# Router logits from raw rows with centred weights, a reordered softmax stage, and a gate store waited for later

### What is the reference?

```python
x = x + gnn0(layernorm(x)); x = x + ffn0(layernorm(x)); x = x + gnn1(layernorm(x)); x = x + ffn1(layernorm(x))

# gnn0, the softmax over the edges that enter a node
m = segment_max(score, tgt); ex = exp(score - m[tgt]); den = segment_sum(ex, tgt)
attn = ex / den[tgt]
# gnn1, its end
embed = leaky_relu(embed, 0.01)
embed = embed / maximum(norm(embed, axis=1), 1e-12)
# ffn1: xt is the layernorm of x (3125 x 256), E = 8 experts, two of them per token
logits = xt @ Wr + br
probs = softmax(logits); top_p, top_idx = top_k(probs, 2)
weights = top_p / top_p.sum(axis=-1, keepdims=True)
xn = (xt - mean(xt)) * rsqrt(var(xt) + 1e-5)        # a second layernorm, of the normalised rows
xe = xn * ln_g + ln_b
y = gelu(xe @ W1[e] + b1[e]) @ W2[e] + b2[e]        # weighed and added for the two experts
```

### What does the change do?

Four things. (1) The router's product takes x_sb itself instead of normalised rows: the mean over the 256 rows of the weights is subtracted from them once (centre_router), and the logits are scaled by the inverse deviation afterwards. The rows for the experts are made by one ScalarE pass from x_sb with the product of both deviations; three groups in this block, two in the next. The deviations and the choice of two experts are each done once for all 25 tiles. (2) Products with the unit matrix (keep_busy) stand between the router's turns, and four in the softmax stage. (3) In the softmax stage ScalarE makes carry_on before the exponents, and fetches the last five values after them. (4) SyncE no longer waits for the gates' store at the routing's end; GpSimd waits for it before its first gather that reads gates.

```diff
@@ softmax stage, ScalarE
-                for t in range(T):
-                    act.wait_ge(s_v0, t + 1)
-                    nc.scalar.activation(v_sb[:, t, :], psV[0:P, t % 2, 0:D], ACT.Copy).then_inc(s_v0e, 1)
-                (exponents)
+                fetch_values(range(EARLY_V))
                 act.wait_ge(s_cont, 1)
                 for t in range(T):
                     last = nc.scalar.activation(carry_on[:, t, :], iota_row[:], ACT.Abs, bias=away[:, t:t + 1])
                 last.then_inc(s_cont, 1)
                 act.wait_ge(s_cont, 2)
                 nc.scalar.activation(carry_on[:], carry_on[:], ACT.Relu, bias=ones[:, 0:1], scale=-1.0).then_inc(s_cont, 1)
+                (exponents)
+                fetch_values(range(EARLY_V, T))
@@ softmax stage, TensorE
                 for t in range(EARLY_V, T):
                     values(t)
+                keep_busy(psL[:, 128:256], 4)
@@ route, SyncE and ScalarE
-                    sp.wait_ge(s_gst, 16)
+                    if ahead:
+                        for i in range(OWN8, NG):
+                            own_norm(act, i)
@@ experts, GpSimd (first_experts alike, before load_base)
                     for b in range(3):
                         load_rows(b)
+                    pool.wait_ge(s_gates, 16)
                     for b in range(2):
                         load_gates(b)
@@ router's block, shared
+        OWN8 = 3
+        def own_norm(act, i):
+            act.wait_ge(s_dev8, 1)
+            for t in range(i * G, (i + 1) * G):
+                last = nc.scalar.activation(n_sb[:, t, :], x_sb[:, t, :], ACT.Identity, bias=shift8[:, t:t + 1],
+                                            scale=inv_dev2[:, 1, t:t + 1])
+            last.then_inc(s_own, 1)
@@ router's block, VectorE
+                def centre_router():
+                    v.wait_ge(s_wsum, 1)
+                    for k in range(KD):
+                        last = nc.vector.scalar_tensor_tensor(wrc[:, k, :], w_sum, -1.0 / D, wr[:, k, :], ALU.mult, ALU.add)
+                    last.then_inc(s_wrc, 1)
+                def deviations():
+                    flat = lambda a: a[:].rearrange("p a t -> p (a t)")
+                    link(nc.vector.tensor_scalar(var2[:, 0], x_mv[:, :, 1], LN_EPS, None, ALU.add))
+                    link(nc.vector.scalar_tensor_tensor(var2[:, 1], var2[:, 0], LN_EPS, x_mv[:, :, 1], ALU.mult, ALU.add))
+                    inverse_root(v, flat(inv_dev2), flat(var2), flat(root2))
+                    nc.vector.scalar_tensor_tensor(shift8[:], x_mv[:, :, 0], -1.0, inv_dev2[:, 1], ALU.mult, ALU.mult).then_inc(s_dev8, 1)
@@ the order of VectorE's work
                 lengths(tiles_of(one))
                 residual(0)
+                residual(1)
                 embedding(3)
                 leaky(3)
-                residual(1)
-                deviations(tiles_of(one))
+                moments(0)
+                moments(1)
                 lengths(tiles_of(two))
                 embedding(4)
                 leaky(4)
                 residual(2)
                 residual(3)
-                deviations(tiles_of(two))
                 lengths(tiles_of(three))
                 residual(4)
-                deviations(tiles_of(three))
-                own_deviations(slice(0, T))
+                for i in range(2, NG):
+                    moments(i)
+                deviations()
                 v.wait_ge(s_br, 16)
-                for n, part in enumerate(TOPS8):
-                    top_two(n, part)
+                top_two()
@@ router's block, ScalarE (its end)
-                (router_rows, fetch_rows, keep_logits, exponents, own_norm mixed, five groups)
+                for i in range(1, NG):
+                    fetch_rows(i)
+                    keep_logits(i - 1)
+                keep_logits(NG - 1)
+                exponents()
+                for i in range(OWN8):
+                    own_norm(act, i)
@@ router's block, TensorE
+                for k in range(KD):
+                    last = nc.tensor.matmul(w_sum, ones[:], wr[:, k, :], start=(k == 0), stop=(k == KD - 1))
+                last.then_inc(s_wsum, 1)
...
                 turn_rows(0)
                 turn_rows(1)
                 route_logits(0)
-                route_logits(1)
-                turn_rows(2)
-                turn_rows(3)
-                route_logits(2)
-                turn_rows(4)
-                route_logits(3)
-                route_logits(4)
+                pe.wait_ge(s_ef, 3 * NG)
+                for i in range(2, NG):
+                    keep_busy(idle_columns, 4)
+                    turn_rows(i)
+                    keep_busy(idle_columns, 3)
+                    route_logits(i - 1)
+                keep_busy(idle_columns, 3)
+                route_logits(NG - 1)
```

More of the change, by code:

```diff
@@ L185, in normalise, with keep_busy @@
             return last
+        def keep_busy(into, n):
+            for _ in range(n):
+                nc.tensor.matmul(into, ident[:], ident[:], start=True, stop=True)
         def turn_tiles(pe, psum, tiles):
@@ L1152, in _, with fetch_values @@
                 act.sem_inc(s_v0e, 2)
-                for t in range(T):
-                    act.wait_ge(s_v0, t + 1)
-                    nc.scalar.activation(v_sb[:, t, :], psV[0:P, t % 2, 0:D], ACT.Copy).then_inc(s_v0e, 1)
[L1156 to L1160, removed]
+                def fetch_values(tiles):
+                    for t in tiles:
+                        act.wait_ge(s_v0, t + 1)
+                        nc.scalar.activation(v_sb[:, t, :], psV[0:P, t % 2, 0:D], ACT.Copy).then_inc(s_v0e, 1)
+                fetch_values(range(EARLY_V))
                 act.wait_ge(s_cont, 1)
@@ L1166, in _ @@
                 nc.scalar.activation(carry_on[:], carry_on[:], ACT.Relu, bias=ones[:, 0:1], scale=-1.0).then_inc(s_cont, 1)
+                for h in range(H):
+                    act.wait_ge(s_m, h + 1)
+                    nc.scalar.activation(fmax[:, h, :], fmax[:, h, :], ACT.Exp).then_inc(s_ex, 1)
+                act.wait_ge(s_m, H + 1)
+                nc.scalar.activation(drop[:], drop[:], ACT.Exp).then_inc(s_ex, 1)
+                fetch_values(range(EARLY_V, T))
             @block.tensor
@@ L1289, in build @@
         s_base = [sem(f"residual{n}_stored") for n in range(2)]
-        def keep_busy(into, n):
-            for _ in range(n):
-                nc.tensor.matmul(into, ident[:], ident[:], start=True, stop=True)
         s_w2f = sem("first_w2_loaded")
@@ L1816, in _, with experts @@
                     link(nc.vector.tensor_copy(from_i[:, 0:n_blocks], goal[:]))
+            return s_gst
         FINISH_LINKS = 17
-        def experts(name, n_blocks, tok, s_tok, total, s_base, W1, W2, b2, own_w1):
+        def experts(name, n_blocks, s_gates, tok, s_tok, total, s_base, W1, W2, b2, own_w1):
             s_x0 = [sem(f"{name}_rows{n}") for n in range(2)]
@@ L2113, in _ @@
                             finish_rows(turns - 1, s)
-        route("r0", 1, NB0, U0, sems2, False)
+        s_gates0 = route("r0", 1, NB0, U0, sems2, False)
         for s in sems2:
@@ L2182, in _ @@
                     pool.wait_ge(s_base[0], 32 * NG + 16)
+                    pool.wait_ge(s_gates0, 16)
                     load_base(0)
@@ L2531, in build @@
         s_leaky = sem("leaky_done")
-        s_br, s_own, s_inv = sem("router_bias_loaded"), sem("own_norm_done"), sem("own_deviations_ready")
+        s_br, s_own = sem("router_bias_loaded"), sem("own_norm_done")
+        s_wsum, s_wrc = sem("router_weights_summed"), sem("router_weights_centred")
         prob8, work8, both8 = (sb(top, name, [P, T, X]) for name in ("prob8", "work8", "both8"))
@@ L2536, in build @@
         warm8 = sb(top, "warm8", [P, 1])
+        inv_dev2 = sb(top, "inv_dev2", [P, 2, T])
+        shift8 = sb(top, "shift8", [P, T])
         s_top8, s_dev8 = sem("exponents8"), sem("deviations8_ready")
@@ L2546, in build @@
             wr = sb(st, "wr", [128, KD, X])
+            wrc = sb(st, "wr_centred", [128, KD, X])
             bn = sb(st, "bn", [P, D])
@@ L2557, in build @@
             inv_len = sb(st, "inv_len", [P, T])
-            inv_dev = sb(st, "inv_dev", [P, T])
-            inv_own = sb(st, "inv_own", [P, T])
-            shift8 = sb(st, "shift8", [P, T])
+            var2 = sb(st, "var2", [P, 2, T])
+            root2 = sb(st, "root2", [P, 2, T])
             tS = [turned8(n) for n in range(2)]
@@ L2569, in build @@
             PARTS8 = ((0, 1), (2, 3), (4,))
-            TOPS8 = ((0, 1, 2), (3, 4))
+            w_sum = psO[:, 2, D:D + X]
+            idle_columns = psO[:, 2, D:D + 128]
             @block.sync
@@ L2647, in residual, with moments @@
                     link(last)
+                    v.sem_inc(s_n8, 1)
+                def moments(i):
                     for t in range(i * G, (i + 1) * G):
@@ L2653, in residual, with top_two @@
                     link(last)
[L2655 to L2668, removed]
```

(41 more changed lines are left out.)

### Where does the old version spend its time?

How to read it: one execution, slowest core, us unless ns; L and a number is a source line. 1 busy time by engine, 2 the same in 40 slices (tenths; PEclk the granted TensorE clock), 3 DMA queues, 4 the chain that set the end, 5 groups by cost and what they waited for, 6 DMA issues and landing times. The chain is left out here.

```text
span 2151.3 us, 40989 instructions
## 1 busy us (share of the span) xinstructions
PE 1805.1 (84%) x12824; PEld 1517.3 (71%) x12825; DVE 1293.7 (60%) x2708; ACT 931.5 (43%) x1837; POOL 1140.2 (53%) x1156
## 2 busy tenths in 40 slices
PE   5738888888875999799619999999778699999998
PEld 4626766666654877566418888788767589999998
DVE  7337987777768543346578889899738712222221
ACT  5426765555544244356352222222334634343333
POOL 2677777777760400046567777677540034444444
PEclk9958988777777899899859999999978699999999
DMA  3597665555556252567577866566650566666664
GB/s 95 152 200 200 173 165 156 156 158 153 159 139 162 60 176 77 146 182 224 166 210 243 263 215 226 195 231 222 233 152 25 175 203 190 207 188 187 193 198 120
DMA packets 201715, 375.00 MB, mean 174 GB/s; under 512 B 44411, under 2 KB 137626, under 8 KB 201471
## 3 DMA queue, kind: packets, MB, share of 16 engines
q1 hardware_dynamic: 136631, 221.38, 33.6%
q0 software_dynamic: 64176, 151.58, 26.4%
q10 hardware_dynamic: 792, 0.57, 0.1%
HBM read 270.14 MB, written 104.18 MB: 174 GB/s over the span
## 5 line engine op out<-in xcount | busy, mean ns | idle before, releaser
L832 POOL DMA_INDIRECT qr<-q_rows,src_t x415 | 396.3, 955 | 126.5 <-issue 125.5
L2378 PE MATMUL psP<-f_part,onehot 125*128 125x256 bf16 x3600 | 409.3, 275 | 27.0 <-DVE onehot L2404 26.9
L2358 POOL DMA_INDIRECT fr<-pair_rows,dst_i x372 | 355.1, 955 | 125.9 <-issue 110.6
L2378 PEld LDWEIGHTS psP<-f_part,onehot 125*128 125x128 bf16 x3600 | 353.5, 99 | 74.2 <-DVE onehot L2404 31.4
L930 PE MATMUL psK<-kp,oh_k 126*128 x1680 | 284.2, 329 | 77.7 <-DVE qr L1044 49.8
L930 PEld LDWEIGHTS psK<-kp,oh_k 126*128 126x128 bf16 x1680 | 188.6, 113 | 155.7 <-issue 84.7
L1959 ACT ACTIVATE m1hT<-m1psH,m1par 128x128 f32<-128x128 f32 x448 | 128.6, 370 | 252.0 <-PE m1psH L1979 252.0
L2416 DVE SCALAR_TENSOR_TENSOR psA<-psA,same,fr 128x256 f32<-128x256 f32 x420 | 206.1, 491 | 36.4 <-DVE psA L2416 14.7
L1979 PEld LDWEIGHTS m1psH<-m1xT,n_rows 128*128 128x128 f32 x1792 | 208.6, 192 | 3.7 <-DVE m1xT L2042 0.9
L1979 PE MATMUL m1psH<-m1xT,n_rows 128*128 128x128 f32 x1792 | 209.1, 275 | 0.7 <-DVE m1xT L2042 0.7
L2002 PE MATMUL m1psY<-w_all,m1hT 128*128 x896 | 204.3, 381 | 0.0
(11 more groups left out here) (509 smaller groups left out, 2834.1 us busy)
## 6 DMA issues: line engine op xcount, KB each, us to landing
n_rows<-in_L_ffn_W_dram SPq DMA_DIRECT2D x56, 1024.0 KB, 5.8
run_rows<-acc SPq DMA_DIRECT2D x84, 640.0 KB
loc<-locals_ SPq DMA_DIRECT2D x85, 157.5 KB
ea<-in_edge_attr_dram SPq DMA_DIRECT2D x84, 140.0 KB
w_first<-in_L_ffn_Wd_dram SPq DMA_DIRECT2D x8, 1024.0 KB, 11.6
w_all<-in_L_ffn_W_dram SPq DMA_DIRECT2D x8, 1024.0 KB, 10.7
m1b<-in_L_ffn_b_dram SPq DMA_DIRECT2D x56, 128.0 KB, 3.1
qr<-q_rows,src_t POOLq DMA_INDIRECT x420
```

Of the source, the lines that this page charges most:

```text
L832: nc.gpsimd.indirect_dma_start(out=qr[:, n % GQ, u, :], out_offset=None, in_=q_rows, in_offset=bass.IndirectOffsetOnAxis(ap=src_t[:, n, u: ...
L2358: nc.gpsimd.indirect_dma_start(out=fr[:, n % GI, u, :], out_offset=None, in_=f_rows, in_offset=bass.IndirectOffsetOnAxis(ap=f_at[:, n * G ...
L2378: last = nc.tensor.matmul(psP[:, k % 2, 0:D], onehot[:, k % 2, t, :], f_part[:, c, t, :], start=(t == 0 and c == 0), stop=(t == T - 1 and ...
```

### How fast was the old version?

| what | us |
|---|---|
| measured, median (lowest to highest) | 2151.56 (2143.99 to 2156.39) |
| the profiled execution's own time; its span | 2153.04; 2151.3 |
| softmax stage, end of VectorE's work | 709.6 |
| VectorE in the router's block: residual of a group, five rows of statistics, five of aggregates | 2.07, 1.73, 0.44 |
| VectorE: one step of an inverse root; one operation on 125x80, 125x120, 125x200 | 0.17 to 0.19; 0.24, 0.28, 0.37 |
| ScalarE in that block: five normalised tiles from x_sb | 2.57 |
| TensorE in that block, last turn and logits of two groups | 2.35 and 8.41, at a granted clock of 0.50 |
| products of the second graph layer end | 1648.3 |
| ScalarE: Abs of 25 tiles, then Relu, in the softmax stage | 7.38, 2.90 |

### Faster or slower?

Run time went down by 1.2%.

The kernel after the change takes 2123.7 us (median of 4 runs, 2115.51 to 2128.7), beside 2152.29 us for the kernel before; the ratio is 0.9879, 95% interval 0.9851 to 0.9906. So the change is worth 26 us (20 to 32) by the ratio; 20 were forecast, and 2123.7 us is at the fast edge of the forecast range, 2123 to 2143. The profiled execution has a span of 2127.0 us, against 2151.3.

What follows compares the result with a forecast made beforehand. The prediction took three serial stretches as bounds, where one engine's chain sets the block's end: router's block, softmax stage, routings. Savings of 14 + 2 + 3 + 1 = 20 us gave 2132 us, range 2123 to 2143.

Steps and rivals of the forecast that it cites:

- the largest term: Router's block: VectorE's shorter chain ends it near 1680 instead of at the last gate at 1694.7; 14 us saved.
- From the products' end to the last residual's end: Router's block, VectorE: embedding and leaky 3.1, residuals 4.1, lengths 2.4, last residual 2.1; end near 1660.5 instead of 1669.6.
- from there to the last gate: Router's block, VectorE: moments 6.6 and one set of deviations 2.8 reach 1670, one choice about 9.5; end near 1680.
- even at the slow clock: Router's block: TensorE turns raw rows once they exist and finishes the last logits before about 1670, whatever its clock.
- a cost under 1 us: Unit products: they cost under 1 us and sit in waits.
- The softmax stage was forecast at 2 us: Softmax stage: earlier carry_on starts the 50 products near 695 instead of 698.5, ending at 705.7; 2 us saved.
- GpSimd's last gather: Softmax stage: at 707.5 it becomes the block's end, which limits the saving to 2 us.
- The first routing was forecast at 3 us: Layer 0: next block begins 4.3 us after TensorE's last work, another change takes 0.6; without the store's wait about 3 saved.
- The second routing was forecast at 1 us: Layer 1: next block begins 2.6 us after VectorE's last work; 1 saved, since gathers then share queues with weight loads.

### Why was the prediction right, and where its sum was off?

Main cause. The change makes the kernel 26 us faster (ratio 0.9879, interval 0.9851 to 0.9906). The largest single part comes from the router's block: from the end of the second graph layer's products to the second routing it took 47.0 us and takes 34.1 in the trace of the changed kernel, 12.9 less, and 36.7 in two other kernels with the same block, 10.3 less. With the router's block changed alone the kernel was 15 us (9 to 20) faster; with only the two other parts, the new softmax order and the later waits for the gates' stores, it was 15 us (9 to 22) faster too. The traces before and after put 5.2 us into the softmax stage and what follows it, 4.4 into the end of the first routing, and 5.9 into the stretch from the second routing's start to the end. The four add up to 28.4 us, less 4.1 by which the remaining stretches were longer: 24.3 between the two traces.

- The direction and the place of the largest term were right: 14 us were forecast for the router's block, 12.9 came. VectorE's work there fell from 37.2 to 28.4 us, by the single set of deviations and the single choice of experts, as forecast. From the products' end to the last residual's end the forecast was 12.2 us (its terms add up to 11.7) and 12.5 were measured; from there to the last gate 19.5 and 20.4.

- The step that the last logits come early enough "even at the slow clock" was wrong. It put them about 22 us behind the products' end. Without the unit products (products with the unit matrix that only keep TensorE at work) between the turns they came 30.2 us behind it, VectorE waited 7.8 us for them, and the stretch took 40.3 us. With them they came after 23.9 us, and VectorE waited 1.5. A turn of five tiles took 2.33 us against 1.23, a group's logits 4.21 against 2.25. So the unit products, which the prediction booked as a cost under 1 us, carry 6.3 of the 12.9 us in these traces, or 3.6 of 10.3 by the two kernels where the stretch took 36.7 us. That 14 us came close is in part luck: the rest of the block's change alone gave 6.7, and a part that was booked as a cost made up for it. The kernel's time does not show this difference: without these unit products the ratio is 0.9875 (0.984 to 0.9909).

- In the old block unit products gave nothing: the kernel before with 21 of them made the stretch 1.1 us longer (48.1) and left the time as it was (ratio 0.9996, 0.9968 to 1.0025). There the turns wait for rows that VectorE and ScalarE normalise first, VectorE has 37.2 us of work to do in any case, and when the last logits were there early, ScalarE fetched them only 1.9 us later. That run also had one wait more ahead of the first turn, which then began 3.3 us later, so it does not show what the unit products alone would do. The rest of the block's change without unit products takes 8.8 us of work from VectorE and gets 6.7, since its idle time rises from 9.8 to 11.9 us; with them that falls to 5.6. Which of early rows, single deviations and single choice is worth how much inside the 6.7 was not taken apart.

- The granted clock in that stretch was 0.53 before and 0.84 after, 1.0 being 2.4 GHz and 0.5 1.2 GHz; before the change TensorE had the full clock up to the products' end, waited 2.9 us for the first normalised rows, and turned them at the low one (2.35 us). The Trainium skill, "TensorE: Matmul & The Clock Gate", Part 1, says "the default state is throttled, and activity releases the throttle", and that how many products run slow differs between runs of one kernel. The traces agree: the same block with the same unit products took 34.1 us in one kernel, at a granted clock of 0.84, and 36.7 in two others, at 0.77, where the last logits ran in 3.9 us instead of 2.4.

- The softmax stage was forecast at 2 us and gave 5.2 (209.65 to 204.40 us from the transpose of the reach columns to the first routing). The forecast took GpSimd's last gather for the end of the block. It is not: gathers queued on GpSimd go on while the other engines are in the next block, at 711.38 us when VectorE had entered it at 707.97. But VectorE then waits 5.1 us for what they fetch, so they do bound the gain: its first attention weights come 32.4 us behind the reach columns instead of 34.3, 1.9 us earlier, which is the forecast's 2. The other 3.4 us lie behind that point. What the forecast missed was TensorE on the other side of the change of block: it begins with 18 unit products, and before the change they ended 3.7 us after the first weighted rows were ready. An earlier start of the block took them off the path; with 9 instead of 18 of them in the kernel before, 1.9 us of it came back without any other edit. The four unit products put into the softmax stage add nothing there: without them the next block began 2.4 us later, and the stretch was 204.5 us all the same, since the rows were ready just as its own unit products ended.

- The first routing was forecast at 3 us and gave 4.4 (28.8 to 24.4 us to TensorE's first work in the next block). The mechanism was as forecast: SyncE's queue waited 13.5 us for the store of the gates, and TensorE's idle time at the change of block fell from 4.28 to 0.56 us. The first gathered rows were turned 4.0 us earlier, counted from the routing's start (35.4 to 31.5 us).

- The second routing was forecast at 1 us, from a change of block of 2.6 us that counts from the start of VectorE's last operation; from its end it is 2.4. To the experts' first product the trace after shows 2.8 us less, but a kernel that still waits for the store showed 4.0 less, so this is not shown to come from the change. Behind that point the forecast had nothing, and the traces have something: from the second routing's start to the end it took 456.0 to 458.3 us in four kernels with the old softmax order and store waits, and 444.3 to 450.2 in four with the new ones, while TensorE's waits for gathered rows in the experts' part fell from 4.2 to 7.5 us to 0.2 to 2.4. So 6 us or more go with these two edits. Why is open; no run changed one of the two without the other.

- The sum of the forecast was 20 us, and the comparison of times gives 26, with 20 to 32 as its interval. The term for the router's block was 1.1 us too large, those for the softmax stage and the first routing 3.2 and 1.4 too small, and 5.9 us in place of 1 came from the second routing's start on. What remains between 28.4 and 26 is less than the 7.4 us by which the remaining stretches differ in the eight traces.

### What carries over to other kernels?

When the clock of TensorE is low in a serial tail, look first at what it waits for: unit products paid 3.6 to 6.3 us where its inputs were ready early, and nothing in a block where they were not. When a block ends sooner, follow every engine into the next one; a filler that sat on the path at the old start can be off it at the new one. A store that only one reader needs is waited for at that reader and not at the change of block. Where parts of a long kernel move by 7 us from trace to trace, measure a change of 5 us by the stretch between two landmarks in the trace; and before a far stretch is called untouched, sort all traces by the edit: here one of 420 us turned out to go with an edit that hardly touches it.

### What was not expected of the hardware?

- The changes of block did not hold GpSimd's queued gathers, in blocks opened with no_gpsimd_drain=True: four of them were issued, up to 712.3 us, after VectorE had finished the block's last work at 707.4.
- The experts' part, with the same work in all kernels, ran from 411.5 to 425.3 us from its first product to the end. The four shortest are the four kernels with the new softmax order and store waits.
